# Second stage's epsilon as an empty group of bn_aggr, and -mean * rstd in one GpSimd operation

## What was changed

For the second stage's statistics, each `bn_aggr` of a block gets nine numbers in place of six: the two groups of `bn_stats`, and a third group with count 0, mean 0 and a sum of squares of EPS * D, so that the variance that comes out already holds epsilon. The last block gets its third group through the joining matmul, which is 27 columns wide in place of 24. GpSimd's list for a block becomes the power, and one `tensor_scalar` that computes mean * rstd * -1. The first stage keeps its list.

```diff
-        spread_parts = sb("spread_parts", [P, PARTS, 6], F32)
+        spread_parts = sb("spread_parts", [P, PARTS * 6 + 3], F32)
...
+        block_spread = sb("block_spread", [P, len(BLOCKS) - 1, 9], F32)
...
-        spread_acc = psum[:, 1, 0:PARTS * 6]
+        spread_acc = psum[:, 1, 0:PARTS * 6 + 3]
...
         def pool_rows(pool):
-            for b in range(LAST):
-                scales(pool, T + b, 1, len(STEPS) + b, 1.0)
-            at = T + LAST
-            pool.wait_ge(var_done, len(STEPS) + len(BLOCKS))
-            nc.gpsimd.tensor_scalar(var_eps[:, at:at + 1], mv[:, at:at + 1, 1], EPS, 1.0, ALU.add, ALU.mult
-                                    ).then_inc(eps_added, 1)
-            pool.wait_ge(eps_added, len(STEPS) + len(BLOCKS))
-            nc.gpsimd.tensor_tensor(rstd[:, at:at + 1], var_eps[:, at:at + 1], minus_half[:, 0:1], ALU.pow
-                                    ).then_inc(rstd_done, 1)
+            for b in range(len(BLOCKS)):
+                of = slice(T + b, T + b + 1)
+                pool.wait_ge(block_var, b + 1)
+                nc.gpsimd.tensor_tensor(rstd[:, of], mv[:, T + b, 1:2], minus_half[:, 0:1], ALU.pow
+                                        ).then_inc(block_rstd, 1)
+                if b < LAST:
+                    pool.wait_ge(block_rstd, b + 1)
+                    nc.gpsimd.tensor_scalar(nmr[:, of], mv[:, T + b, 0:1], rstd[:, of], -1.0, ALU.mult, ALU.mult
+                                            ).then_inc(block_nmr, 1)
...
-                act.wait_ge(stat_done, len(STEPS) + b + 1)
+                act.wait_ge(block_nmr, b + 1)
...
-            nc.vector.memset(own_part[:], 0.0).then_inc(part_zeroed, 1)
+            nc.vector.memset(own_part[:], 0.0)
+            nc.vector.memset(spread_parts[:, PARTS * 6:PARTS * 6 + 2], 0.0)
+            nc.vector.memset(spread_parts[:, PARTS * 6 + 2:], EPS * D / PARTS)
+            nc.vector.memset(block_spread[:, :, 6:8], 0.0)
+            nc.vector.memset(block_spread[:, :, 8:9], EPS * D).then_inc(part_zeroed, 1)
...
-                linked(nc.vector.bn_stats(bn6[:, T + b, 0, :], x1[:, b, :]))
-                nc.vector.bn_aggr(mv[:, T + b, :], bn6[:, T + b, 0, :]).then_inc(var_done, 1)
+                linked(nc.vector.bn_stats(block_spread[:, b, 0:6], x1[:, b, :]))
+                nc.vector.bn_aggr(mv[:, T + b, :], block_spread[:, b, :]).then_inc(block_var, 1)
...
-            dve.wait_ge(own_part_made, 1)
...
-            nc.vector.bn_aggr(mv[:, T + LAST, :], spread_acc).then_inc(var_done, 1)
+            nc.vector.bn_aggr(mv[:, T + LAST, :], spread_acc).then_inc(block_var, 1)
...
-            nc.tensor.matmul(spread_acc, same_row[:], spread_parts[:].rearrange("p q n -> p (q n)"), start=True, stop=True
+            nc.tensor.matmul(spread_acc, same_row[:], spread_parts[:], start=True, stop=True
```

More of the change, by code:

```diff
@@ L153, in own_rows @@
         own_part = sb("own_part", [P, PARTS, 6], F32)
-        spread_parts = sb("spread_parts", [P, PARTS, 6], F32)
+        spread_parts = sb("spread_parts", [P, PARTS * 6 + 3], F32)
         same_row = sb("same_row", [P, P], F32)
         SETS = T + len(BLOCKS)
-        bn6 = sb("bn6", [P, SETS, 2, 6], F32)
+        bn6 = sb("bn6", [P, T, 2, 6], F32)
+        block_spread = sb("block_spread", [P, len(BLOCKS) - 1, 9], F32)
         mv = sb("mv", [P, SETS, 2], F32)
@@ L223, in own_rows @@
         h2_made = sem("h2_made")
+        block_var = sem("block_var")
+        block_rstd = sem("block_rstd")
+        block_nmr = sem("block_nmr")
         rows_made = [sem(f"rows_made{b}") for b in range(len(BLOCKS))]
@@ L488, in dve_rows @@
             dve.wait_ge(bias_added, len(BLOCKS))
+            dve.wait_ge(own_part_made, 1)
             for b in range(LAST):
@@ L502, in dve_rows @@
             linked(nc.vector.bn_stats(spread_last[:], x1_last[:]))
-            dve.wait_ge(own_part_made, 1)
-            nc.vector.tensor_tensor(spread_parts[:], spread_last[:].rearrange("p (a n) -> p a n", a=1).broadcast_to(
+            nc.vector.tensor_tensor(spread_parts[:, 0:PARTS * 6].rearrange("p (q n) -> p q n", n=6), spread_last[:].rearrange("p (a n) -> p a n", a=1).broadcast_to(
                 [P, PARTS, 6]), own_part[:], ALU.mult).then_inc(parts_spread, 1)
@@ L507, in dve_rows @@
             dve.wait_ge(parts_joined, 1)
-            nc.vector.bn_aggr(mv[:, T + LAST, :], spread_acc).then_inc(var_done, 1)
+            nc.vector.bn_aggr(mv[:, T + LAST, :], spread_acc).then_inc(block_var, 1)
             add_rows(2)
             s = T + LAST
-            dve.wait_ge(rstd_done, len(STEPS) + len(BLOCKS))
+            dve.wait_ge(block_rstd, len(BLOCKS))
             linked(nc.vector.tensor_scalar(h2_last[:], x1_last[:], mv[:, s, 0:1], rstd[:, s:s + 1], ALU.subtract,
```

## The program it belongs to

```python
def _layernorm(x, axis=-1, eps=1e-05):
    m = jnp.mean(x, axis=axis, keepdims=True)
    v = jnp.var(x, axis=axis, keepdims=True)
    return (x - m) / jnp.sqrt(v + eps)

h = jnp.maximum(_layernorm(x), 0.0)            # first stage's layernorm
x = x + (adj @ (h @ weight) + bias)            # x: 3327 x 512, adj: 3327 x 3327
h = jnp.maximum(_layernorm(x), 0.0)            # second stage's layernorm
x = x + aggregator_factor @ h                  # identity factor on the fast path
```

## The kernel as it stood

| | before |
|---|---|
| median of 3 runs | 86.41 us |
| the profiled execution, its own time | 85.25 us |
| span of its slowest core (core 3) | 84.2 us |
| spans of the 8 cores | 83.6 to 84.2 us |
| PE busy | 71.1 us (84%) |
| DVE (VectorE) busy | 62.6 us (74%) |
| ACT (ScalarE) busy | 60.8 us (72%) |
| POOL (GpSimd) busy | 45.4 us (54%) |
| chain that ended last, share of PE | 65% |
| chain that ended last, share of POOL | 1% |

### One profiled run, no edit

How to read it: one execution, slowest core, us unless ns; L and a number is a source line. 1 busy time by engine, 2 the same in 40 slices (tenths; PEclk the granted TensorE clock), 3 DMA queues, 4 the chain that set the end, 5 groups by cost and what they waited for, 6 DMA issues and landing times.

```text
span 84.2 us, 1640 instructions; the slowest of 8 cores (83.6 to 84.2 us)
## 1 busy us (share of the span) xinstructions
PE 71.1 (84%) x421; PEld 36.8 (44%) x421; DVE 62.6 (74%) x115; ACT 60.8 (72%) x84; POOL 45.4 (54%) x103
## 2 busy tenths in 40 slices
PE   1994759988999999999999999999999999991100
PEld 0330325533555555555555555555555544450100
DVE  3061999999997979999999999952783186587740
ACT  1523289599999999999999977989966599223300
POOL 3634557655814040779888889889970000543500
PEclk9999999999999999999999999999999999999965
DMA  0998999999999999999999710000000000003241
GB/s 2 264 142 206 295 319 320 327 339 328 352 339 323 320 345 338 339 329 323 334 275 276 117 37 0 0 0 4 4 4 8 4 8 0 0 0 125 75 177 48
DMA packets 5717, 14.83 MB, mean 176 GB/s; under 512 B 708, under 2 KB 1860, under 8 KB 5572
## 3 DMA queue, kind: packets, MB, share of 16 engines
q1 hardware_dynamic: 5556, 14.44, 55.7%
q10 hardware_dynamic: 144, 0.21, 0.8%
HBM read 13.80 MB, written 0.85 MB: 174 GB/s over the span
## 4 chain that ended last, share of the span: by engine, by line
PE 65%; DMA 11%; SPq 7%; ACT 4%; DVE 4%; issue 3%; POOL 1%; DVEq 0%; ACTq 0%; POOLq 0%
PE psum L522 19%; PE psum L523 18%; PE psum L526 18%; DMA adjT<-adjT_own 11%; SPq L235 3%; PE psum L564 3%; PE psum L560 3%; PE psum L559 3%; SPq L239 3%; ACT psum L345 2%; ACT h_hi L357 1%; SPq L231 1%; ACT psum L395 1%; DVE bn L492 1%; DVE x_own L476 1%
## 5 line engine op out<-in xcount | busy, mean ns | idle before, releaser
L522 PE MATMUL psum<-a_hi,h_hi 128*128 128x416 f16 x104 | 35.2, 339 | 2.1 <-ACT h_hi L374 1.4
L523 PE MATMUL psum<-a_lo,h_hi 128*128 128x416 f16 x104 | 35.2, 339 | 0.0
L526 PE MATMUL psum<-a_hi,h_lo 128*128 128x416 f16 x104 | 20.7, 339 | 1.4 <-DVE h_lo L426 0.9
L401 DVE BATCH_NORM_STATS2 bn<-x 128x6 f32<-128x512 f32 x26 | 16.8, 682 | 4.2 <-DMA x<-x_own 4.2
L345 ACT ACTIVATE psum<-x,nmr,rstd 128x512 f32<-128x512 f32 x25 | 18.6, 774 | 1.7 <-DVE h_lo L434 0.9
L279 POOL TENSOR_SCALAR var_eps<-mv 128x2 f32<-128x2 f32 (+1 forms) x18 | 5.8, 321 | 25.7 <-DVE mv L407 13.3
L414 DVE SCALAR_TENSOR_TENSOR a_lo<-adjT,a_hi 128x832 f16<-128x832 f32 (+1 forms) x15 | 16.4, 1093 | 2.2 <-ACT a_hi L366 2.0
L434 DVE TENSOR_TENSOR h_lo<-psum,h_hi 128x1024 f16<-128x1024 f32 (+1 forms) x14 | 15.5, 1110 | 2.5 <-ACT h_hi L357 2.5
L522 PEld LDWEIGHTS psum<-a_hi,h_hi 128*128 128x128 f16 x104 | 10.1, 97 | 11.9 <-issue 4.3
L366 ACT ACTIVATE a_hi<-adjT 128x832 f16<-128x832 f32 (+1 forms) x15 | 11.9, 796 | 3.7 <-DMA adjT<-adjT_own 3.7
L526 PEld LDWEIGHTS psum<-a_hi,h_lo 128*128 128x128 f16 x104 | 10.0, 98 | 10.0 <-issue 2.4
(11 more groups left out here) (58 smaller groups left out, 52.5 us busy)
## 6 DMA issues: line engine op xcount, KB each, us to landing
x<-x_own SPq DMA_DIRECT2D x11, 512.0 KB, 14.9
adjT<-adjT_own SPq DMA_DIRECT2D x11, 416.0 KB, 17.1
w_raw<-w SPq DMA_DIRECT2D x1, 1024.0 KB, 19.5
x<-x_own SPq DMA_DIRECT2D x3, 256.0 KB, 6.2
out<-rows_out SPq DMA_DIRECT2D x3, 256.0 KB, 3.3
adjT<-adjT_own SPq DMA_DIRECT2D x3, 208.0 KB, 7.5
x<-x_own SPq DMA_DIRECT2D x2, 128.0 KB, 3.1
bias<-b SPq DMA_DIRECT2D x1, 256.0 KB, 20.5
```

The source lines that it names most:

```text
L401: nc.vector.bn_stats(bn6[:, t, 0, :], x[:, t, :]).then_inc(spread_done, 1)
L522: nc.tensor.matmul(g_acc[c], hi, a_hi[:, t % RING, :], start=(t == 0), stop=False)
L523: nc.tensor.matmul(g_acc[c], hi, a_lo[:, t % RING, :], start=False, stop=False)
L526: return nc.tensor.matmul(g_acc[c], h_lo[:, t % RING, c * P:(c + 1) * P], a_hi[:, t % RING, :], start=False, stop=(t == T - 1))
```

## On the chip

Change in run time: -0.92%.

The changed kernel takes 85.07 us (median of 15 runs), the kernel before 85.85 us (15 runs). The ratio is 0.9908, 95% interval 0.988 to 0.9936. Of 85.85 us that is 0.79 us less, with 0.55 to 1.03 us as its interval. By the bound of 2% the time is the same; clear of its own uncertainty it is faster.

A forecast was written before the change was run, and what follows sets the result against it. The prediction took TensorE's first stage as most of the 84.2 us span, left alone, and the tail's serial chain as setting the end; a gain of 0.42 us, cut to about 0.3, gave 86.1 us, range 85.4 to 86.7 us.

The forecast's parts named there:

- the removed operations lie on the path that sets the end: Tail after the last product: engines work one after the other, so an operation removed from GpSimd's list there shortens the path.
- The row addition's move from 79.41 to about 79.0: Third block's tail: without epsilon operation and negation ahead of the power, VectorE's last row addition moves from 79.41 to about 79.0.
- the prediction's way to the other side: New tensor_scalar and wider matmul each cost a few tenths more than the replaced forms; nothing gained, 86.7 us.
- The smaller gain at the tie, 0.3 us: Last normalisation: row addition near 79.7 and power near 79.66 tie, so it starts near 79.77, 0.3 us earlier.
- The stores and the flag follow it: End of the kernel: stores and flag come after the last normalisation and follow its 0.3 us earlier start.
- fall into VectorE's wait for the first x: Kernel start: the extra fills fit into VectorE's wait for the first x, which is longer than they are.

## Review

### Why the prediction missed

The prediction forecast a gain of 0.3 us, to 86.1 us, with 85.4 to 86.7 us as the range. Measured was a gain of 0.79 us (0.55 to 1.03) and 85.07 us.

**The main cause of the measured outcome.** Two things add up. The smaller is the shorter chain, with which the last store was issued 0.30 us sooner. The larger has nothing to do with the layernorm: the change puts four small fills into VectorE's instruction list. With these four fills and one moved wait alone, and GpSimd as before, the kernel measured 0.9925 (0.9879 to 0.997) and, repeated, 0.9913 (0.9886 to 0.994). With the whole change but the fills issued by GpSimd, so that VectorE's list is as long as before, 0.9978 (0.9952 to 1.0003) was left. By the spans averaged over the cores, against the kernel before on the same chip, the fills and the wait gave 0.49 and 0.46 us, the whole change, measured again, 0.81 us, and the change without VectorE's fills 0.11 us (each within 0.1 to 0.2 us either way).

What the longer list does at the end is seen in the traces. Before, an instruction fetch of 8,192 bytes started 0.87 to 1.40 us after the last store's issue, on all eight cores in two profiles. In the changed kernel it started between 0.53 us before and 0.03 us after the issue. The store's packets then took 0.92 us and not 1.33 and 1.15, and from the issue to the end 2.69 and 2.68 us passed and not 3.06 and 2.87, which is 0.28 us less in the mean. With the fills put behind the first stage and no wait moved, the fetch moved in the same way, 2.58 us passed from the issue to the end, which is 0.39 us less than the mean of the two profiles before, and the kernel measured 0.9951 (0.9915 to 0.9986), a gain of 0.42 us. That the fetch is what stretches the store is also seen inside one execution: in the changed kernel with the removed GpSimd operations put back as dead work, one core's fetch ran from 0.06 to 0.98 us after the issue, and its store's packets took 1.26 us where the other seven cores took 0.90 to 0.94.

The Trainium skill, in its page "Runtime: NRT & Kernel Launch", section "Instruction fetch mechanics", says that prefetch is purely sequential and that a taken branch with its target outside the pages held forces a DMA fetch. On core 3 of the kernel before the trace can be read by the branch: VectorE's came at 82.06 us and the fetch at 82.16. On three cores of the kernel with the fills on GpSimd it can't, as the fetch started 0.24 to 0.49 us ahead of that branch, and in the changed kernel it came 0.92 us ahead of it on core 3. The sequential reading fits all ten profiles. When the fetch started, VectorE had started 239 or 240 of the 240 instructions that the trace shows of the short list, and 237 to 243 of the 244 of the longer one, so the place in VectorE's list stayed and its end moved away. It doesn't go by the other lists: with the fills alone, where ScalarE's and GpSimd's lists are those of before, it started with three instructions of each still to come on 23 of 24 cores, and in the kernel before with none on 15 of 16. That the place in the list is the reason is read from these counts; the fills were put in two places, but no other number of them was tried.

**The path: right.** The step "the removed operations lie on the path that sets the end" held. From the third block's product addition to the last rows' addition it took 5.34 us before, on every core, and 4.95 us after, on every core in two profiles. In a second profile of the kernel before it was 5.33 to 5.34 us on four cores and 5.40 to 5.56 on the others, where the matmul that joins the last block's parts ran at a lower granted clock (0.50 to 0.71) and took up to 0.60 us in place of 0.37. That the shorter path alone gives a shorter time is less clear: with the fills on GpSimd the gain was 0.19 us and not clear of zero.

**The row addition's move from 79.41 to about 79.0: too large.** It forecast 0.41 us; from the third addition it moved by 0.33 us (4.22 to 3.89). The new multiplication, which reads rstd as a per-partition scalar, took 0.26 to 0.27 us where the old product had taken 0.19. That was the prediction's way to the other side, together with the wider matmul: they cost 0.08 us and less than 0.01 us (0.372 to 0.375 us) and not some tenths. The price it put on that way, 86.7 us with "nothing gained", isn't its own sum either; nothing gained was 86.41 us.

**The smaller gain at the tie, 0.3 us: a little too small.** The last normalisation waits for the third block's row addition and for the last block's power, and the prediction took the smaller of the two gains. It measured 0.38 us at that normalisation. The last block's path gained 0.34 us by the epsilon and 0.07 us by the wait for the column masks, which the diff takes out of it; the prediction didn't count that wait. With the epsilon group but the negation kept apart, the last rows came 5.00 us after the third addition on seven cores, so the epsilon and that wait are 0.34 of the 0.39 us.

**"The stores and the flag follow it": this step failed.** It took the time from the last rows to the end as fixed. On the issue side the last store gained only 0.30 of the 0.39 us (5.71 and 5.79 us before, 5.41 and 5.49 after), as SyncE's issue of the third store scattered (from its start to the last store's issue 0.65 to 1.00 us passed in the changed kernel). On the other side that stretch became 0.28 us shorter by the fetch. The sum by the profiles is 0.30 + 0.28 = 0.58 us, inside the interval of 0.55 to 1.03 but at its lower end. What makes up the other 0.2 us stays open. It may be real, as the other kernels with VectorE's fills at the start show more of it. From the third addition to the end the fills with the moved wait took 0.36 and 0.25 us less than the kernel before, where the ratios say 0.64 and 0.75; the changed kernel with dead operations took 0.26 us less, and the ratio says 0.92. With the late fills the two agree (0.35 and 0.42), and with the fills on GpSimd too (0.16 and 0.19). So an effect of the early fills on the first stage isn't excluded; the spans speak against it, as early and late fills averaged 83.48 and 83.49 us on one chip.

**The fills "fall into VectorE's wait for the first x": right for their duration, wrong for their effect.** They ran from 1.72 to 1.82 us and the first statistics came at 5.53 us on core 3. At least part of their effect came 80 us later, as four instructions more in the list.

**The level.** 86.41 us was the median of three runs; over 15 runs it is 85.85. So 0.56 us of the miss in the time is the base. A gain of 0.3 us from 85.85 would have been 85.55 us. With the measured base the change itself would still have been put at less than half of what it was.

### What to carry to other kernels

In a kernel that ends with a branch and a store, look at the instruction queues in the DMA view of the last microseconds. A fetch that starts shortly ahead of the store's packets or among them stretched them by 0.2 to 0.45 us here, and four more instructions on one engine moved it. When a change of arithmetic moves the time by more than its path explains, run its harmless instructions alone, and the change with the instruction count put back. On the chain itself, epsilon as one more group of the aggregation is nearly free (0.20 against 0.18 us for nine against six elements) and removes one whole operation with its hand-over.

### What the runs showed of the hardware

- A gap in an engine's list that waits for no data can depend on how many instructions stand ahead of it. From the start of the last rows' addition to the flag VectorE took 0.48 us in the three profiles with the shorter list, and 0.21 us in the seven with the longer one, on every core.
- A fetch of instructions that is early isn't free either. In the kernel before with the four fills and the moved wait added it took 1.1 to 1.5 us on three cores of one profile, and the store's first packet came 1.6 to 1.9 us after its issue in place of 1.3. In the changed kernel with the negation kept apart it took 1.3 to 1.9 us on four cores, the first packet came after 1.6 to 2.3 us, and from the issue to the end 2.88 us passed in the mean.
- A small matmul in the tail can meet either level of TensorE's clock. The one that joins the last block's parts, which TensorE sat idle 0.80 us for, took 0.37 us at a granted clock of 1.00 and 0.59 us at 0.50, the lower of its two levels (1.2 and 2.4 GHz). On the cores where it was 0.59 the last rows came 0.22 us later, with the same program in the same execution.
- In the first stage VectorE's low parts of adj took 1044 and 980 ns in the mean in the kernel before and 928 and 924 ns in the changed one. The end of that stage didn't come sooner with it in these profiles (the third addition started at 75.17 and 74.92 us before, and at 75.45 and 75.47 us after). In the kernel before with the four fills added they took 929 and 968 ns when the fills stood at the start, and 973 ns when they stood behind the first stage.
